# Perceiver attention on one core: softmax denominators from their own matmuls instead of ones packed into V's windows

## The chip, the cores and the metric

The kernel runs on one core of a Trainium2 chip. The metric is device time in microseconds (us) for one execution of the whole program; the reported time is the median of several runs. Engines are named as in the profile: PE is TensorE, DVE is VectorE, ACT is ScalarE, POOL is GpSimd, SP issues most of the transfers.

## The reference

Six layers with residuals run over `x` of 64 batches x 64 positions x 128 channels, each after a layer norm: a masked cross attention to a context of 128 keys with 2 heads, a single-head self attention, a feed-forward net with one expert per batch, a second cross attention (16 heads of 8), a block-causal self attention with a global token (16 heads of 8), and a top-2-of-8 mixture of experts. The change touches the fourth and fifth, whose core is

```
# L1_xattn: 64 queries, 128 keys      L1_attn: 64 queries, 65 keys (a global token first)
att = softmax(einsum('bhqd,bhkd->bhqk', Q, K) * SCALE (+ mask))     # 16 heads, head dim 8
out = einsum('bhqk,bhkd->bhqd', att, V)
return out.reshape(B, N, 128) @ Wo + bo
```

## The kernel before

Every engine has its own program; semaphores order them. The 4096 rows are 32 tiles of 128 rows (two batches). Layer 4 and layer 5 run as one stream of 64 turns, one tile of one layer per turn: 32 turns with 128 keys, called the first stage here, then 32 with 65 keys, the second. `run_turns` lays out the turns: some are written out, the middle of each stage is a loop. PE's loops are 12 passes of two turns in the first stage and 6 passes of four turns in the second. During the second stage the router of layer 6 runs beside the attention (`router_*`, `chosen_pair`, `addressed`), and after the last turn its remaining tiles drain; then the expert slots of layer 6 begin.

The turn is a software pipeline over tiles. In turn c PE does, in this order (`pe_turn`): the router's row transpose (L1641), the scores of tile c (`scores`, L1591; in the second stage a mask matmul L1585 first), the probability-weighted values of tile c-2 (`weighted`, L1612), the transpose of tile c+1's normalised rows (L1678), the transposed logits of tile c-1 in four parts (`turned_logits`, L1626), between these parts the output projection of tile c-3 (L1688), the router's logits and ranks (L1646, L1653 to L1657), the K and Q projections (L1699 to L1703) and the V projection (L1717).

DVE takes the maximum of the scores (L1297) and subtracts it (L1200), both straight from the score banks; PE's next `scores` waits for that subtraction. Then DVE normalises the weighted values, folds the finished row into running statistics (`bn_stats`, L1312), and does the router's choices. ACT copies projections out of PSUM and takes the exponentials (`exponential`, L811), in four parts with the other copies between. POOL normalises rows, spreads Q over head masks (L682) and adds the output to `x`.

`weighted` makes, per turn, 32 matmuls (64 records in the trace, as a float32 matmul shows as two), each with 32 stationary columns and 64 moving ones. Four neighbouring matmuls go to the four strips of 32 output partitions. The stationary operand is a window of 32 columns of `vm`. Before, a window of head m holds V in 8 columns and ones in 8 others (`HD * ((m + 2) % RH)`), so that one matmul gives a head's output and its denominator. The output bank `O_ps` therefore holds two halves in which outputs and denominators lie interleaved by head, and shifted against each other by 16 partitions. To sort them, ACT makes two masked copies (L883, into `nd4`), DVE merges them with the bank (L1303), takes the reciprocal (L1306), moves it by 16 partitions (`stream_shuffle`, L1316) and multiplies (L1318, into `oT4`). `weighted` of the next turn waits for the merge (`d_sorted`). The ones are put into `vm` by eight small memsets of POOL (L636) ahead of the first turn.

Of the kernel before, what the change touches and what calls it, by code (L numbers as in the profile page):

```python
# [15 lines left out]
P = 128  # L16
# [29 lines left out]
SKIP = 1e6  # L46
OUTS = 4
RK = (G + 1) * E
SWAP = list(range(RC // 2, RC)) + list(range(RC // 2))
VAR_AT, POW_AT, ROW_AT, RT_AT, PICK_AT, RANK_AT, TABLE_AT, SEND_AT = 7, 8, 9, 10, 13, 14, 14, 15  # L50
RT0 = 4
ROUTED = SEND_AT + TILES
# [20 lines left out]
def perceiver_kernel(nc, x, ctx, ctxT, mask, cols, rows, br, iota8, ident, headmask, sel2, qneg, e64, esel,  # L73
                     w_kv0, w_qkv0, w_o0, w_qkv1, w_r2, w_down2, w_up2, b_up2,
                     w_q4, w_k4, w_v4, w_o4, w_qkv5, w_o5, w_r6, w_gate6, w_up6, w_down6, b_down6, out):
    with ExitStack() as stack:
        def sb(name, shape, dt=F32):
            return stack.enter_context(nc.sbuf_tensor(name, shape, dt))

        def sem(name):  # L80
            return stack.enter_context(nc.semaphore(name))
# [33 lines left out]
        id_sb = sb("id_sb", [P, P])  # L115
        hm_sb = sb("hm_sb", [P, 2 * HP])
        hm4 = sb("hm4", [P, RH])
        halves = sb("halves", [P, 2])
        bv4c = sb("bv4c", [P, 2])
        sel2_sb = sb("sel2_sb", [2, P], BF16)  # L120
        qneg_sb = sb("qneg_sb", [P, P], BF16)
# [118 lines left out]
        qm = pairs("qm", [P, 2, RH, S])  # L240
        vm = pairs("vm", [P, RH * (2 * P + HD)])
        oT4 = pairs("oT4", [P, P])
        nd4 = pairs("nd4", [P, 2, P])
        rd4, rs4 = pairs("rd4", [P, P]), pairs("rs4", [P, P])
        ysb = sb("ysb", [P, 4, C + E + RK])
        T_ps = bank[0]
        A_ps, O_ps = bank[1]
# [64 lines left out]
        d_ctx, d_normed, d_turned, d_xT, d_proj, d_qk = (two("d_ctx"), sem("d_normed"), sem("d_turned"), sem("d_xT"),  # L312
                                                         sem("d_proj"), sem("d_qk"))
        d_v, d_qm, d_scores, d_nmx, d_sub = sem("d_v"), sem("d_qm"), sem("d_scores"), sem("d_nmx"), sem("d_sub")
        d_pT, d_pTs, d_o, d_on = sem("d_pT"), sem("d_pTs"), sem("d_o"), sem("d_on")
        d_halves, d_nd, d_sorted, d_rden, d_rs = sem("d_halves"), sem("d_nd"), sem("d_sorted"), sem("d_rden"), sem("d_rs")
        d_y, d_xb, d_upd, d_ys, d_vp = sem("d_y"), sem("d_xb"), sem("d_upd"), sem("d_ys"), sem("d_vp")
        d_ones, d_gtok, d_bq = sem("d_ones"), sem("d_gtok"), sem("d_bq")
        d_bvr, d_bvw, d_bo, d_centred = sem("d_bvr"), sem("d_bvw"), sem("d_bo"), sem("d_centred")
# [228 lines left out]
        def _(pool):  # L548
# [79 lines left out]
            for s in range(2):  # L628

                nc.gpsimd.memset(vm[s][:, :], 0.0).then_inc(d_ones, 1)  # L630
            pool.wait_ge(d_ones, 2)
            for s in range(2):
                for m in range(RH):
                    windows = vm[s][:, 2 * P * m:2 * P * (m + 1)].rearrange("p (w y) -> p w y", y=RC)
                    at = HD * ((m + 2) % RH)
                    nc.gpsimd.memset(windows[:, :, at:at + HD], 1.0).then_inc(d_ones, 1)  # L636
            pool.wait_ge(stat_rstd, stat_early(2) + 1)
            pool.wait_ge(d_bo, 1)

# [78 lines left out]
        def _(act):  # L718
# [82 lines left out]

            act.wait_ge(d_bq, 1)
            act.wait_ge(d_gtok, 2)
            act.wait_ge(d_ones, 2 + 2 * RH)
            act.wait_ge(d_halves, 2)

            def exponential(u, c, k, r):

# [44 lines left out]
            def act_turn(t, c, k):  # L853
                u = 2 * t + c
                if k is None:
                    router_rows(c - TILES)
                if alive(k, c + 1):
                    s, at = (c + 1) % 2, stage_of(k, c + 1)
                    act.wait_ge(d_turned, u + 2)
                    if at == 0:  # L860
                        nc.scalar.activation(xT[s][:, 0:P], A_ps[:, 0:P], ID).then_inc(d_xT, 1)  # L861
                    else:
                        nc.scalar.activation(xg[s][:, :, 1:KX], A_ps[:, 0:P].rearrange("p (b q) -> p b q", b=2),
                                             ID).then_inc(d_xT, 1)
                if alive(k, c - 1):
                    exponential(u, c, k, 0)
                projected(t, c, k)
                if alive(k, c + 1):
                    keys = KEYS[at]
                    act.wait_ge(d_proj, u + 2)  # L870
                    qT, kT = xT[s][:, 256:384], kT4[s][:, 0:2 * keys]
                    if at == 0:
                        nc.scalar.activation(qT, A_ps[:, 0:P], ID, bias=bq4s[:, 0:1], scale=SC4).then_inc(d_qk, 1)  # L873
                        nc.scalar.activation(kT, A_ps[:, P:P + 2 * keys], ID, bias=col(BK4)).then_inc(d_qk, 1)
                    else:
                        nc.scalar.activation(qT, A_ps[:, 0:P], ID, scale=SC5).then_inc(d_qk, 1)
                        nc.scalar.activation(kT, A_ps[:, P:P + 2 * keys], ID).then_inc(d_qk, 1)
                if alive(k, c - 2):
                    act.wait_ge(d_o, u - 1)
                    if alive(k, c - 4):  # L880
                        act.wait_ge(d_on, u - 3)
                    for i in range(2):
                        ins = nc.scalar.activation(nd4[c % 2][:, i, :], O_ps[:, (1 - i) * P:(2 - i) * P], ID,  # L883
                                                   scale=halves[:, 0:1])
                    ins.then_inc(d_nd, 1)
                if alive(k, c - 1):
                    exponential(u, c, k, 1)
                if alive(k, c - 1):
                    exponential(u, c, k, 2)
                if alive(k, c):  # L890

                    keys = KEYS[stage_of(k, c)]
                    act.wait_ge(d_vp, u + 1)
                    for h in range(2):
                        ins = nc.scalar.activation(
                            vm[c % 2][0:keys, :].rearrange("p (h x) -> p h x", x=2 * P + HD)[:, :, h * P:(h + 1) * P]
                            .rearrange("p h (g y) -> p h g y", y=RC)[:, :, :, 0:HD],
                            A_ps[0:keys, 0:2 * P].rearrange("p (g h y) -> p h g y", h=RH, y=2 * HD)[:, :, :, h * HD:(h + 1) * HD],
                            ID)
                    ins.then_inc(d_v, 1)  # L900
                if alive(k, c - 1):
                    exponential(u, c, k, 3)
# [28 lines left out]
        def _(dve):  # L931
# [252 lines left out]
            dve.wait_ge(stat_rstd, stat_early(2))  # L1184


            link(v.tensor_reduce(hm4[:, :], hm_sb[:, :].rearrange("p (r h) -> p h r", h=RH), AX_X, ADD))
            dve.wait_ge(d_bvw, 1)
            v.tensor_tensor(rows_sb[:, BO4, :], rows_sb[:, BO4, :], A_ps[:, 0:C], ADD).then_inc(d_bo, 1)

# [8 lines left out]
                dve.wait_ge(d_nmx, 2 * u + half + 1)  # L1199
                v.tensor_tensor(dst, scores, spread(top, keys), SUB).then_inc(d_sub, 1)  # L1200

            for i in range(2):
                v.tensor_tensor(halves[:, i:i + 1], hm4[:, 2 * i:2 * i + 1], hm4[:, 2 * i + 1:2 * i + 2], ADD).then_inc(d_halves, 1)
            dve.wait_ge(f_tables, 7)
            link(v.tensor_scalar(upper[:, :], upper_f[:, :], 0.0, None, ALU.is_gt))
            link(v.tensor_scalar(lower[:, :, :], lower[:, :, :], 0.0, None, ALU.is_ge))
# [84 lines left out]
            def dve_turn(t, c, k):  # L1291
# [7 lines left out]
                    shifted(u, c, k, 0)  # L1299
                    shifted(u, c, k, 1)  # L1300
                if alive(k, c - 2):
                    dve.wait_ge(d_nd, u - 1)
                    v.scalar_tensor_tensor(nd4[c % 2][:, :, :], O_ps[:, 0:2 * P].rearrange("p (h q) -> p h q", h=2),  # L1303
                                           halves[:, 1:2], nd4[c % 2][:, :, :], MUL, ADD).then_inc(d_sorted, 1)
                    dve.wait_ge(d_sorted, u - 1)
                    v.reciprocal(rd4[c % 2][:, :], nd4[c % 2][:, 0, :]).then_inc(d_rden, 1)  # L1306
                if alive(k, c - 4):
                    dve.wait_ge(d_upd, u - 3)
                    if k is not None:
                        dve.wait_ge(d_rden, u - 1)  # L1310
                    tile = u - 4 - stage_of(k, c - 4) * TILES
                    v.bn_stats(stats[:, bass.ds(tile * 6, 6)], xt(tile))  # L1312
                if alive(k, c - 2):
                    if k is None:
                        dve.wait_ge(d_rden, u - 1)
                    v.stream_shuffle(rs4[c % 2][:, :], rd4[c % 2][:, :], SWAP).then_inc(d_rs, 1)  # L1316
                    dve.wait_ge(d_rs, u - 1)
                    v.tensor_tensor(oT4[c % 2][:, :], nd4[c % 2][:, 1, :], rs4[c % 2][:, :], MUL).then_inc(d_on, 1)  # L1318
                if k is None:
                    router_choice(c - TILES)  # L1320

# [62 lines left out]
        def _(pe):  # L1384
# [211 lines left out]
            def weighted(u, c, k):  # L1596

                s, keys = c % 2, KEYS[stage_of(k, c - 2)]
                pe.wait_ge(d_pTs, RG * (u - 2) + RG)
                pe.wait_ge(d_v, u - 1)  # L1600
                if alive(k, c - 3):
                    pe.wait_ge(d_sorted, u - 2)
                if alive(k, c - 4):
                    pe.wait_ge(d_ys, u - 3)
                for half in range(2):
                    for b in range(2):
                        for i in range(2):
                            for g in range(RG):
                                j, h, m = g % 2 * RH + 2 * half + i, g // 2, 2 * half + i
                                strip = slice(g * RC, (g + 1) * RC)  # L1610
                                at = 2 * P * m + P * h + 2 * RC * b + RC * (g % 2)
                                ins = mm(O_ps[strip, half * P + b * S:half * P + (b + 1) * S], vm[s][0:keys, at:at + RC],  # L1612
                                         probsT[s][0:keys, j // 2, b, j % 2, h * S:(h + 1) * S],
                                         start=(half == 0 and b == 0 and i == 0), stop=(i == 1), skip_group_check=True)
                ins.then_inc(d_o, 1)

            def turned_logits(u, c, k, r):
# [227 lines left out]
```

## Time and profile before

| | |
|---|---|
| median of 3 runs | 1027.37 us (1026.32 to 1027.44) |
| the profiled execution | 1027.37 us, of which the span of its instructions is 1025.6 |
| PE busy | 830.7 us, 81% of the span |
| DVE busy | 779.0 us, 76% |
| ACT busy | 531.6 us, 52% |
| POOL busy | 488.8 us, 48% |
| mean granted TensorE clock | 0.927 of full speed |

The 64 turns lie between about 390 and 842 us. Shares over the whole span average over stages with different limits, so the turns are to be read by windows. Matmuls overlap: the time that one takes from the work behind it is the distance between starts, and not its duration.

### The profile page before, as it was taken

To read this page: it belongs to the slowest core of one execution; us is meant where nothing else is said; L and a number is where in the kernel's file an instruction comes from. 1 tells how busy PE (TensorE), PEld (TensorE's weight loads), DVE (VectorE), ACT (ScalarE), POOL (GpSimd) and SP (SyncE) were. 2 spreads that over 40 slices of the span, in tenths; PEclk is the share of its full clock that TensorE was granted. 3 is DMA by queue.
4 is the path that set the end of the run, shared out by engine and by line. 5 is a ranking of instruction groups with operands and counts; after the bars stand their busy time and mean duration, and the time that the engine had idled before them with its cause. 6 is when DMAs were issued, how large, how long until landed. Compare 5 with 4: busy or idle time off the path is not lost.

```text
span 1025.6 us, 31283 instructions
## 1 busy us (share of the span) xinstructions
PE 830.7 (81%) x11495; PEld 683.4 (67%) x11495; DVE 779.0 (76%) x2119; ACT 531.6 (52%) x1518; POOL 488.8 (48%) x649
## 2 busy tenths in 40 slices
PE   1599999977958896888888879999989962499990
PEld 1367777755735575777777768888878751399990
DVE  5869999855983654899999989778889985166664
ACT  1246666643532422556556546667778774244440
POOL 2666666642022224334333344444677757266661
PEclk9999999987957998999999989999999985699995
DMA  8000000005916500000000000000000001588866
GB/s 280 0 2 1 0 0 0 0 1 238 407 65 135 100 0 8 14 16 15 12 15 14 13 14 3 3 1 0 16 21 21 21 26 50 166 247 254 250 175 246
DMA packets 37485, 73.04 MB, mean 71 GB/s; under 512 B 9222, under 2 KB 22911, under 8 KB 37160
## 3 DMA queue, kind: packets, MB, share of 16 engines
q1 hardware_dynamic: 32872, 63.70, 20.1%
q0 software_dynamic: 4544, 8.47, 2.4%
q8 instruction: 38, 0.62, 0.3%
q14 instruction: 31, 0.25, 0.1%
HBM read 43.45 MB, written 33.29 MB: 75 GB/s over the span
## 4 chain that ended last, share of the span: by engine, by line
PE 33%; issue 24%; POOL 16%; DVE 16%; ACT 6%; DMA 2%; POOLq 1%; SPq 1%; DVEq 0%; ACTq 0%
POOL ys L709 7%; PE quad L1568 3%; PE quad L1470 3%; PE bank L1612 3%; PE quad L1591 3%; PE bank L1626 2%; POOL xs L656 2%; DVE big L1037 2%; PE bank L1561 2%; PE bank L1442 2%; PE quad L1473 2%; ACT nd L883 1%; ACT probsT L811 1%; POOL x_sb L691 1%; POOL rstd L555 1%
## 5 line engine op out<-in xcount | busy, mean ns | idle before, releaser
L1626 PE MATMUL bank<-id_sb,big 128*128 128x128 f32 (+1 forms) x1024 | 148.8, 279 | 16.8 <-ACT probsT L811 16.1
L682 POOL TENSOR_TENSOR qm<-xT,hm 128x512 f32<-128x512 f32 x64 | 66.5, 1039 | 196.0 <-ACT xT L873 131.6
L811 ACT ACTIVATE probsT<-bank 128x512 f32<-128x512 f32 (+1 forms) x256 | 146.4, 603 | 13.0 <-PE bank L1626 12.6
L1626 PEld LDWEIGHTS bank<-id_sb,big 128*128 128x128 f32 (+1 forms) x1024 | 115.9, 141 | 30.4 <-ACT probsT L811 22.5
L1297 DVE TENSOR_REDUCE sm<-quad 128x8 f32<-128x1024 f32 (+1 forms) x128 | 117.0, 956 | 23.9 <-PE quad L1591 22.2
L1200 DVE TENSOR_TENSOR big<-quad,sm 128x1024 f32<-128x1024 f32 (+1 forms) x128 | 116.6, 952 | 0.0
L709 POOL DMA_INDIRECT ys<-ysl,ys_row x78 | 76.5, 980 | 49.4 <-issue 33.2
L1591 PE MATMUL quad<-kT,qm 32*128 32x128 f32 (+1 forms) x2048 | 71.4, 276 | 22.7 <-DVE big L1200 18.7
L555 POOL TENSOR_TENSOR rstd<-st_v,neg_half 128x8 f32<-128x8 f32 (+1 forms) x12 | 30.4, 2531 | 122.5 <-DVE st_v L954 122.5
L1591 PEld LDWEIGHTS quad<-kT,qm 32*128 32x128 f32 x2048 | 64.9, 189 | 29.2 <-issue 25.1
L1356 DVE SCALAR_TENSOR_TENSOR big<-quad,ctx_sb,big 128x256 f32<-128x256 f32 x78 | 37.7, 484 | 58.7 <-ACT big L917 58.7
L1612 PE MATMUL bank<-probsT,vm 128*32 128x64 f32 (+1 forms) x4096 | 72.1, 222 | 4.3 <-issue 3.1
L1751 PE MATMUL quad<-xTs,ctx_sb 128*128 128x256 f32 x312 | 75.4, 385 | 0.0
L584 POOL TENSOR_TENSOR sm<-sm,neg_half 128x8 f32<-128x8 f32 x32 | 52.6, 1644 | 46.5 <-DVE sm L1007 46.5
L656 POOL DMA_INDIRECT xs<-rowbuf,xs_row x64 | 63.1, 986 | 16.8 <-issue 15.9
L1612 PEld LDWEIGHTS bank<-probsT,vm 128*32 128x32 f32 (+1 forms) x4096 | 61.3, 111 | 11.1 <-issue 3.8
L861 ACT ACTIVATE xT<-bank 128x128 f32<-128x128 f32 x32 | 8.9, 277 | 104.8 <-PE bank L1678 104.8
L1306 DVE RECIPROCAL rd<-nd 128x128 f32<-128x128 f32 x64 | 61.0, 953 | 2.2
L1751 PEld LDWEIGHTS quad<-xTs,ctx_sb 128*128 128x128 f32 x312 | 57.4, 194 | 6.4
L917 ACT ACTIVATE big<-quad,ctx_sb 128x256 f32<-128x256 f32 x78 | 37.0, 474 | 34.9 <-PE quad L1751 34.9
L1303 DVE SCALAR_TENSOR_TENSOR nd<-bank,halves,nd 128x256 f32<-128x256 f32 x64 | 30.6, 479 | 22.7 <-ACT nd L883 22.7
L1470 PE MATMUL quad<-wkv,xT 96*128 96x256 f32 x128 | 41.5, 453 | 3.4 <-ACT xT L727 3.4
(275 smaller groups left out, 2126.0 us busy)
## 6 DMA issues: line engine op xcount, KB each, us to landing
xs<-rowbuf SPq DMA_DIRECT2D x34, 520.0 KB, 6.3
ctx_sb<-wpack SPq DMA_DIRECT2D x39, 450.0 KB, 4.1
xr<-xs SPq DMA_DIRECT2D x39, 130.0 KB, 3.2
ctx_sb<-in_ctx SPq DMA_DIRECT2D x4, 768.0 KB, 8.0
ctxT_s<-in_ctxT SPq DMA_DIRECT2D x32, 96.0 KB, 1.9
x_sb<-in_x SPq DMA_DIRECT2D x4, 512.0 KB, 6.6
ctx_sb<-up_bias SPq DMA_DIRECT2D x4, 512.0 KB, 7.3
feat_T<-ys SPq DMA_DIRECT2D x4, 512.0 KB, 6.6
```

The lines of the kernel that those rows point to most:

```text
L656: nc.gpsimd.indirect_dma_start(xs, bass.IndirectOffsetOnAxis(ap=xs_row[g % 3][:, i:i + 1], axis=0), rowbuf[g % 3][:, i * ROW:(i + 1) * ROW ...
L682: nc.gpsimd.tensor_tensor(qm[s][:, :, :, :], xT[s][:, 256:384].rearrange("p (b q) -> p b q", b=2).unsqueeze(2).to_broadcast([P, 2, RH, S]) ...
L709: nc.gpsimd.indirect_dma_start(ys, bass.IndirectOffsetOnAxis(ap=ys_row[b][:, j:j + 1], axis=0), ysl[b][:, j, :], None, bounds_check=2 * SP ...
L811: nc.scalar.activation(pT[(c - 1) % 2][0:keys, r * 512:(r + 1) * 512], T_ps[r % 2][0:keys, :], EXP).then_inc(d_pTs, 1)
L1200: v.tensor_tensor(dst, scores, spread(top, keys), SUB).then_inc(d_sub, 1)
L1297: v.tensor_reduce(top, scores, AX_X, MAX).then_inc(d_nmx, 1)
L1306: v.reciprocal(rd4[c % 2][:, :], nd4[c % 2][:, 0, :]).then_inc(d_rden, 1)
L1470: mm(KV_ps[:, b, :], cnT[s][0:CC, b * M:(b + 1) * M], wkv0[:, :], start=True, stop=True)
L1591: ins = mm(quad[:, r, (2 * b + i) * keys:(2 * b + i + 1) * keys], qm[s][rows, b, 2 * i:2 * i + 2, :], kT4[s][rows, b * keys:(b + 1) * keys ...
L1612: ins = mm(O_ps[strip, half * P + b * S:half * P + (b + 1) * S], vm[s][0:keys, at:at + RC], probsT[s][0:keys, j // 2, b, j % 2, h * S:(h + ...
L1626: ins = nc.tensor.transpose(T_ps[r % 2][0:keys, m * P:(m + 1) * P], logits[:, m, :], ident_ap)
L1751: ins = mm(gu_ps(u, f)[:, i, :], wgu[u % NB][:, i, f, :], xTs[u % 2][:, :], start=True, stop=True)
```

## The change

The ones leave V's windows. A new constant `ones4` holds, for each head m of a strip, a block of 32 columns with ones in the 8 columns of that head. `weighted` runs two parts: part 0 multiplies the windows of V over all four heads m into the first 128 columns of `O_ps`, part 1 multiplies `ones4` over the same probabilities into the next 128 columns. Outputs and denominators then have the same layout. ACT's two masked copies, DVE's merge and the shuffle are gone; DVE takes the reciprocal straight from the bank and multiplies straight from the bank, one behind the other, and `bn_stats` comes after. Three waits move: DVE's reciprocal waits for `weighted` (`d_o`) and for the copy of the output projection of the same turn (`d_ys`), and the next `weighted` waits for the multiplication (`d_on`) instead of the merge.

```diff
-        halves = sb("halves", [P, 2])
+        ones4 = sb("ones4", [P, RH * (RC + HD)])
...
# POOL, ahead of the turns
-            pool.wait_ge(d_ones, 2)
-            for s in range(2):
-                for m in range(RH):
-                    windows = vm[s][:, 2 * P * m:2 * P * (m + 1)].rearrange("p (w y) -> p w y", y=RC)
-                    at = HD * ((m + 2) % RH)
-                    nc.gpsimd.memset(windows[:, :, at:at + HD], 1.0).then_inc(d_ones, 1)
+            nc.gpsimd.memset(ones4[:, :], 0.0).then_inc(d_ones, 1)
+            pool.wait_ge(d_ones, 3)
+            nc.gpsimd.memset(ones4[:, :].rearrange("p (h x) -> p h x", x=RC + HD)[:, :, 0:HD], 1.0).then_inc(d_ones, 1)
...
# ACT, act_turn, behind the copies of Q and K
-                if alive(k, c - 2):
-                    act.wait_ge(d_o, u - 1)
-                    if alive(k, c - 4):
-                        act.wait_ge(d_on, u - 3)
-                    for i in range(2):
-                        ins = nc.scalar.activation(nd4[c % 2][:, i, :], O_ps[:, (1 - i) * P:(2 - i) * P], ID,
-                                                   scale=halves[:, 0:1])
-                    ins.then_inc(d_nd, 1)
...
# DVE, dve_turn, behind the two subtractions
                 if alive(k, c - 2):
-                    dve.wait_ge(d_nd, u - 1)
-                    v.scalar_tensor_tensor(nd4[c % 2][:, :, :], O_ps[:, 0:2 * P].rearrange("p (h q) -> p h q", h=2),
-                                           halves[:, 1:2], nd4[c % 2][:, :, :], MUL, ADD).then_inc(d_sorted, 1)
-                    dve.wait_ge(d_sorted, u - 1)
-                    v.reciprocal(rd4[c % 2][:, :], nd4[c % 2][:, 0, :]).then_inc(d_rden, 1)
+
+                    dve.wait_ge(d_o, u - 1)
+                    if alive(k, c - 3):
+                        dve.wait_ge(d_ys, u - 2)
+                    v.reciprocal(rd4[c % 2][:, :], O_ps[:, P:2 * P]).then_inc(d_rden, 1)
+                    dve.wait_ge(d_rden, u - 1)
+                    v.tensor_tensor(oT4[c % 2][:, :], O_ps[:, 0:P], rd4[c % 2][:, :], MUL).then_inc(d_on, 1)
                 if alive(k, c - 4):
                     dve.wait_ge(d_upd, u - 3)
-                    if k is not None:
-                        dve.wait_ge(d_rden, u - 1)
                     tile = u - 4 - stage_of(k, c - 4) * TILES
                     v.bn_stats(stats[:, bass.ds(tile * 6, 6)], xt(tile))
-                if alive(k, c - 2):
-                    if k is None:
-                        dve.wait_ge(d_rden, u - 1)
-                    v.stream_shuffle(rs4[c % 2][:, :], rd4[c % 2][:, :], SWAP).then_inc(d_rs, 1)
-                    dve.wait_ge(d_rs, u - 1)
-                    v.tensor_tensor(oT4[c % 2][:, :], nd4[c % 2][:, 1, :], rs4[c % 2][:, :], MUL).then_inc(d_on, 1)
...
# PE, weighted
                 if alive(k, c - 3):
-                    pe.wait_ge(d_sorted, u - 2)
+                    pe.wait_ge(d_on, u - 2)
                 if alive(k, c - 4):
                     pe.wait_ge(d_ys, u - 3)
-                for half in range(2):
+                for part in range(2):
                     for b in range(2):
-                        for i in range(2):
+                        for m in range(RH):
                             for g in range(RG):
-                                j, h, m = g % 2 * RH + 2 * half + i, g // 2, 2 * half + i
+                                j, h = g % 2 * RH + m, g // 2
                                 strip = slice(g * RC, (g + 1) * RC)
                                 at = 2 * P * m + P * h + 2 * RC * b + RC * (g % 2)
-                                ins = mm(O_ps[strip, half * P + b * S:half * P + (b + 1) * S], vm[s][0:keys, at:at + RC],
+                                lhs = vm[s][0:keys, at:at + RC] if part == 0 else ones4[0:keys, m * RC:(m + 1) * RC]
+                                ins = mm(O_ps[strip, part * P + b * S:part * P + (b + 1) * S], lhs,
                                          probsT[s][0:keys, j // 2, b, j % 2, h * S:(h + 1) * S],
-                                         start=(half == 0 and b == 0 and i == 0), stop=(i == 1), skip_group_check=True)
+                                         start=(part == 0 and b == 0 and m == 0), stop=(m == RH - 1),
+                                         skip_group_check=True)
```

## Rows read from the trace of the kernel before

**Rows 1.** Windows: busy us (instructions) per engine, granted clock, DMA share, GB/s.

```profile
443.79:592.57 148.78, 126.36 (x2584) 108.53 (x2584) 141.25 (x211) 86.58 (x252) 53.97 (x103) 1.00 0.05 14
629.43:825.25 195.82, 180.12 (x3952) 157.75 (x3952) 166.48 (x482) 145.69 (x455) 116.47 (x184) 1.00 0.04 11
405.00:842.00 437.00, 382.56 (x8060) 332.15 (x8058) 387.74 (x848) 286.65 (x865) 212.50 (x352) 0.98 0.04 13
592.57:629.43 36.86, 30.65 (x623) 26.93 (x627) 33.51 (x60) 19.58 (x60) 17.71 (x28) 0.91 0.03 8
```

**Rows 2.** Groups of instructions, 443.79 to 592.57: busy us, mean ns, idle before.

```profile
L883 ACT ACTIVATE nd<-bank,halves 128x128 f32<-128x128 f32 x42 | 13.2, 373 | 0.0
```

**Rows 3.** The same view, 629.43 to 825.25.

```profile
L883 ACT ACTIVATE nd<-bank,halves 128x128 f32<-128x128 f32 x60 | 19.0, 377 | 0.0
```

**Rows 4.** PE's waits, 440 to 590: us in total, times, longest.

```profile
PE quad L1591 <- DVE big L1200: 16.2, 21, 0.9
PE bank L1626 <- ACT probsT L811: 6.2, 21, 0.3
```

**Rows 5.** Timeline, one first-stage turn: start, duration, engine, idle before and releaser.

```profile
486.33 1.17 PE L1591 MATMUL quad<-kT,qm 32*128 32x128 f32 x32 [0.87 <-DVE big L1200]
...
487.43 1.10 PE L1612 MATMUL bank<-probsT,vm 128*32 128x64 f32 x64
...
488.46 0.33 PE L1678 MATMUL bank<-id_sb,xn 128*128 128x128 f32 x1
...
488.56 2.35 DVE L1297 TENSOR_REDUCE sm<-quad 128x8 f32<-128x1024 f32 x2
...
490.46 0.47 ACT L874 ACTIVATE kT<-bank,cols_sb 128x256 f32<-128x256 f32 x1
...
490.83 2.35 DVE L1200 TENSOR_TENSOR big<-quad,sm 128x1024 f32<-128x1024 f32 x2
...
490.98 0.71 PE L1717 MATMUL bank<-wv,ctxT_s 96*128 96x128 f32 x4
...
493.09 0.47 DVE L1303 SCALAR_TENSOR_TENSOR nd<-bank,halves,nd 128x256 f32<-128x256 f32 x1
...
493.60 0.95 DVE L1306 RECIPROCAL rd<-nd 128x128 f32<-128x128 f32 x1
...
494.80 0.29 DVE L1312 BATCH_NORM_STATS2 stats<-x_sb  x1 [0.25 <-DVE rd L1306]
```

**Rows 6.** PE's waits, 640 to 820.

```profile
PE bank L1626 <- ACT probsT L811: 6.0, 27, 0.3
PE bank L1641 <- issue: 3.9, 19, 0.2
PE bank L1653 <- DVE r_m L1239: 2.8, 4, 0.9
```

**Rows 7.** Timeline, one second-stage turn with the router beside it.

```profile
653.46 1.01 PE L1591 MATMUL quad<-kT,qm 32*128 32x65 f32 x32
...
655.77 1.30 DVE L1200 TENSOR_TENSOR big<-quad,sm 128x520 f32<-128x520 f32 x2
...
656.73 0.27 ACT L851 ACTIVATE ysb<-bank 128x136 f32<-128x136 f32 x1
...
658.92 0.46 ACT L895 ACTIVATE vm<-bank 65x128 f32<-65x128 f32 x2
...
659.48 0.30 PE L1641 MATMUL bank<-id_sb,rx 128*128 128x128 f32 x1 [0.21 <-issue]
```

**Rows 8.** PE's waits over the whole span.

```profile
PE quad L1591 <- POOL qm L682: 3.9, 1, 3.9
...
PE bank L1612 <- issue: 3.1, 3, 2.0
PE bank L1688 <- DVE oT L1318: 2.9, 1, 2.9
```

**Rows 9.** Timeline of POOL ahead of the first turn.

```profile
386.95 0.76 POOL L636 MEMSET vm<- 128x64 f32 x8
```

More of the change, by code:

```diff
@@ L48 @@
 RK = (G + 1) * E
-SWAP = list(range(RC // 2, RC)) + list(range(RC // 2))
 VAR_AT, POW_AT, ROW_AT, RT_AT, PICK_AT, RANK_AT, TABLE_AT, SEND_AT = 7, 8, 9, 10, 13, 14, 14, 15
@@ L242, in perceiver_kernel @@
         oT4 = pairs("oT4", [P, P])
-        nd4 = pairs("nd4", [P, 2, P])
-        rd4, rs4 = pairs("rd4", [P, P]), pairs("rs4", [P, P])
+        rd4 = pairs("rd4", [P, P])
         ysb = sb("ysb", [P, 4, C + E + RK])
@@ L314, in perceiver_kernel @@
         d_v, d_qm, d_scores, d_nmx, d_sub = sem("d_v"), sem("d_qm"), sem("d_scores"), sem("d_nmx"), sem("d_sub")
-        d_pT, d_pTs, d_o, d_on = sem("d_pT"), sem("d_pTs"), sem("d_o"), sem("d_on")
-        d_halves, d_nd, d_sorted, d_rden, d_rs = sem("d_halves"), sem("d_nd"), sem("d_sorted"), sem("d_rden"), sem("d_rs")
+        d_pT, d_pTs, d_o, d_rden, d_on = sem("d_pT"), sem("d_pTs"), sem("d_o"), sem("d_rden"), sem("d_on")
         d_y, d_xb, d_upd, d_ys, d_vp = sem("d_y"), sem("d_xb"), sem("d_upd"), sem("d_ys"), sem("d_vp")
@@ L803, in _ @@
             act.wait_ge(d_gtok, 2)
-            act.wait_ge(d_ones, 2 + 2 * RH)
-            act.wait_ge(d_halves, 2)
+            act.wait_ge(d_ones, 4)
             def exponential(u, c, k, r):
@@ L1184, in _ @@
             dve.wait_ge(stat_rstd, stat_early(2))
-            link(v.tensor_reduce(hm4[:, :], hm_sb[:, :].rearrange("p (r h) -> p h r", h=RH), AX_X, ADD))
+            v.tensor_reduce(hm4[:, :], hm_sb[:, :].rearrange("p (r h) -> p h r", h=RH), AX_X, ADD)
             dve.wait_ge(d_bvw, 1)
@@ L1200, in shifted @@
                 v.tensor_tensor(dst, scores, spread(top, keys), SUB).then_inc(d_sub, 1)
-            for i in range(2):
-                v.tensor_tensor(halves[:, i:i + 1], hm4[:, 2 * i:2 * i + 1], hm4[:, 2 * i + 1:2 * i + 2], ADD).then_inc(d_halves, 1)
             dve.wait_ge(f_tables, 7)
@@ L1601, in weighted @@
                 if alive(k, c - 3):
-                    pe.wait_ge(d_sorted, u - 2)
+                    pe.wait_ge(d_on, u - 2)
                 if alive(k, c - 4):
                     pe.wait_ge(d_ys, u - 3)
-                for half in range(2):
+                for part in range(2):
                     for b in range(2):
-                        for i in range(2):
+                        for m in range(RH):
                             for g in range(RG):
-                                j, h, m = g % 2 * RH + 2 * half + i, g // 2, 2 * half + i
+                                j, h = g % 2 * RH + m, g // 2
                                 strip = slice(g * RC, (g + 1) * RC)
                                 at = 2 * P * m + P * h + 2 * RC * b + RC * (g % 2)
-                                ins = mm(O_ps[strip, half * P + b * S:half * P + (b + 1) * S], vm[s][0:keys, at:at + RC],
+                                lhs = vm[s][0:keys, at:at + RC] if part == 0 else ones4[0:keys, m * RC:(m + 1) * RC]
+                                ins = mm(O_ps[strip, part * P + b * S:part * P + (b + 1) * S], lhs,
                                          probsT[s][0:keys, j // 2, b, j % 2, h * S:(h + 1) * S],
-                                         start=(half == 0 and b == 0 and i == 0), stop=(i == 1), skip_group_check=True)
+                                         start=(part == 0 and b == 0 and m == 0), stop=(m == RH - 1),
+                                         skip_group_check=True)
                 ins.then_inc(d_o, 1)
```

## The prediction

> **What bounds the kernel now.** First I read busy time and clock in windows [rows 1]. The reader is to see that the 64 turns are two regimes. In the first stage's loop (443.79 to 592.57) DVE is busy 141.25 of 148.78 us and PE 126.36; in the second stage (629.43 to 825.25) PE is busy 180.12 of 195.82 and DVE 166.48. The clock is 1.00 in both, which is the 2.4 GHz level. ACT's masked copies, two a turn, count the turns: 42 are 21 turns [rows 2], 60 are 30 [rows 3]. So a first-stage turn takes 7.085 us with 6.02 of PE work, a second-stage turn 6.53 with 6.00.
>
> Then PE's waits, stage by stage. In the first stage PE loses 16.2 us to DVE's subtraction ahead of the scores and 6.2 to ACT's exponential ahead of the last transposes [rows 4]; together they are all of its idle time (148.78 less 126.36 is 22.4, or 1.07 a turn). In the second stage no wait on the subtraction is left; PE's waits are short ones, on the exponential (6.0), ahead of the router's transpose (3.9) and on the router's choice (2.8) [rows 6].
>
> Last, the timeline of a turn, for what stands behind what. In the first stage DVE starts the maximum at 488.56, although the scores had given way to `weighted` at 487.43 [rows 5]: DVE still had the merge, the reciprocal, the shuffle and the product of the turn before to do. DVE sets that loop, PE the other.
>
> **What the added matmuls cost.** `weighted` starts at 487.43 and the next matmul at 488.46 [rows 5]: 64 records in 1.03 us, 16.1 ns each. The added part has 64 records a turn of the same tile shapes, in the same order over the four strips, so I charge 1.03 us a turn, 65.9 us in 64 turns. It lies on PE's own queue, and nothing on that queue can hide it but time in which PE now waits. From below: the weight loads and matmuls can't vanish, but all idle time could, and between 405 and 842 that is 437.00 less 382.56, 54.4 us [rows 1]; the floor is then 65.9 - 54.4 = +11.5 us. From above, the added records might run as far apart as the score matmuls, 32 records from 486.33 to 487.43, 34 ns each [rows 5]; that is a rival below. I take 16.1, the row of the same shape.
>
> **What it takes off.** ACT loses its two copies, 13.2 us in 21 turns [rows 2] and 19.0 in 30 [rows 3], about 0.63 a turn. They stand between the copy of K and the exponential that frees PE's last transposes, so that exponential can start when the copy of K ends, at 490.93, and has until the V projection, which starts at 490.98 and takes 0.71, is through [rows 5]. The wait on the exponential should go in both stages. DVE loses the merge (0.47) and the shuffle; the reciprocal (0.95) and the product stay. The trace has no reciprocal that reads the bank. From below its price is the same 0.95; for what the bank may add, the merge reads 256 columns of that bank in 0.47 us, 1.9 ns a column, against the 7.4 that the reciprocal spends on one of its 128 columns [rows 5], so I keep 0.95, and at most 0.47 for the product. DVE's turn in the first stage is then 2.35 + 2.35 + 0.95 + 0.25 (the gap behind the reciprocal) + 0.47 + 0.29 = 6.7 us at most.
>
> **First stage.** PE needs 6.02 + 1.03 = 7.05 us, DVE 6.7: PE becomes the bound, and the time that DVE gives back is eaten. 21 turns of 7.05 are 148.0, 0.8 less than now. I add about 0.1 a turn for edges that the wait on DVE covers today, such as a loop's branch on PE: **+1 us**. The new wait of `weighted` for the product: counted from the scores, the subtraction ends at about 1.2 + 2.35 + 2.35 = 5.9, the product by 7.6; the next `weighted` comes at 7.05 + 1.10 = 8.15. Half a microsecond covers it; each 0.1 beyond would cost 2 us in 21 turns.
>
> **Second stage.** 30 turns at 1.03 are +30.9. Regained: the wait on the exponential, 6.0 in 180 us, 6.4 in the window; and the wait on the router's choice, 2.8, since DVE has less to do and longer turns to do it in. Not regained: the wait ahead of the router's transpose. It ends when ACT's copy of V ends (658.92 + 0.46, PE starts at 659.48 [rows 7]), and with the last transposes moved up by 0.3 and ACT's copy of V by about as much, it stays. 30.9 - 6.4 - 2.8 = **+21.7 us**. The new wait of DVE for the output projection's copy: that copy ends at 657.00, 3.54 after the scores at 653.46, and comes 1.03 later, at 4.6; the subtraction ends at 657.07, 3.6 after them [rows 7]. So DVE will stand about 1 us in each of these turns, with the reciprocal, the product, `bn_stats` and the router's choices queued behind. The product is through by 4.6 + 0.95 + 0.25 + 0.47 = 6.3; PE needs it at about 7.2 + 0.95 = 8.2. Cost nothing, with 1.9 us of cover.
>
> **The rest.** 13 turns lie outside these windows: +13.4 us. Idle time there is 54.4 - 22.4 - 15.7 = 16.3. Of it 3.1 are PE waiting for its own instructions inside `weighted`, which stays. The 3.9 before the scores at the change of stages, a chain DVE, POOL, PE [rows 8], should shrink by 2.3: DVE gets to that chain earlier and PE later. Of the 2.9 at the last output projection [rows 8], 1.7 go with the copies, merge and shuffle ahead of it. Of the other 6.4, short waits of the kinds that go elsewhere, I take 6. Sum +3.4. The window around the change of stages has a granted clock of 0.91 [rows 1]; with a shorter wait there I take 1 us back. The eight small memsets on POOL's way to the first turn (0.76 [rows 9]) become two: -0.5.
>
> **Sum.** 1 + 21.7 + 3.4 - 1 - 0.5 = +24.6. The profiled execution took 1027.37 us, 1025.6 of it span, and is the median of the runs shown; so 1027.4 + 24.6 = **1052 us**, 2.4% slower.
>
> **Rivals.** *The added work is hidden* (faster). The place is `weighted`. If its added records overlapped with those before them and cost x a turn, the first stage would gain until DVE's 6.7 bounds it, and the sum falls by about 61 us for each microsecond of x: it is zero at x = 1.03 - 24.6/61 = 0.63, under 10 ns a record. At 0.4 the time would be about 1014. For it speaks that DVE and ACT really lose 0.8 and 0.63 us a turn; against it that these are the same shapes at 16.1 ns on an engine that is already busy 92% of the second stage [rows 1]. Chance 0.07, of which 0.05 faster, 0.02 the same.
>
> *The added records don't pack* (slower still). At the scores' 34 ns they cost 2.2 us a turn, and 61 turns' worth of the 1.17 more gives +71, so 1123. Against it: same strips, same order. Chance 0.04. The Trainium skill has a rule in this direction, in "TensorE: Matmul & The Clock Gate", section "Back-to-back issue gap": for up to 64 moving columns, starts never come closer than about 25 ns. As an estimate from that page the addition would be 1.6 us a turn and the time about 1087. The trace doesn't agree: 16.1 ns between starts in this kernel, where four strips take turns.
>
> *PE runs out of instructions.* PE's code for a turn grows by 64 loads and 64 matmuls. In `weighted` it has waited for instructions three times, once for 2.0 us [rows 8], all ahead of the loops. If the longer loop bodies met that wait once per pass, 18 passes at 2.0 add 36: 1088. Against it: in both loop windows PE's waits show none of it, and today's four-turn body is already longer than the new two-turn one; only the new four-turn body (6 passes, +12) is without precedent. Chance 0.05.
>
> **Numbers.** The forecast has 0.84. Its own ends: +11.5 if every idle moment is used (1039), and +41 if PE regains only the wait on the subtraction, half of the rest's 16.3 and nothing else (65.9 - 16.2 - 8.2; 1069). These also hold the four-turn part of the last rival, so the range is 1039 to 1069. A difference under 0.2%, 2 us, would not be told from none. Slower by more: 0.84 + 0.04 + 0.05 = 0.93; the same 0.02; faster 0.05.
>
> **What would show it.** `weighted` with 128 records in about 2.06 us between its start and the next matmul. PE's wait on the subtraction gone in the first stage, turns of 7.1 us, PE near 99% busy, DVE now waiting for scores. Second-stage turns near 7.25, the wait on the exponential gone, the one ahead of the router's transpose still there, DVE standing before the reciprocal. I am wrong if a new wait of PE on the product shows, if first-stage turns are shorter than 7.0, or if `weighted` takes clearly less or more than 2.06.

## The result and the profile after

The median went from 1026.84 us (1022.21 to 1027.44) to 1051.82 us (1049.25 to 1054.66), four runs each: a ratio of 1.0251, 95% interval 1.0217 to 1.0286. The profiled execution took 1048.23 us, 20.9 more than that of before, with a span of 1046.4; all comparisons of traces below are between these two, so about 4 of the 25 us between the medians lie in no trace. The total is where the forecast put it, but two of its three parts are not: their errors are of opposite sign, so the agreement is partly luck.

The page after (busy us, share, instructions; then the packets, MB and share of the queue that brings the engines their own code; before, that queue had 38 packets, 0.62 MB):

```profile
span 1046.4 us, 39111 instructions
PE 879.2 (84%) x15591; PEld 742.8 (71%) x15591; DVE 738.0 (71%) x1925; ACT 501.4 (48%) x1390; POOL 489.0 (47%) x643
...
q8 instruction: 49, 0.80, 0.3%
...
L1289 DVE RECIPROCAL rd<-bank 128x128 f32<-128x128 f32 x64 | 61.0, 953 | 43.6 <-ACT ysb L844 43.1
```

PE is busy 48.5 us longer, DVE 41.0 less, ACT 30.2 less. The reciprocal from the bank takes 953 ns, as it took from SBUF.

Windows of after, cut at starts of score matmuls, in the columns of [rows 1]. In order: the 22 turns of the first stage's loop behind its first pass; the 8 written-out turns around the change of stages; the first pass of the four-turn loop; its five later passes; then two neighbouring turns inside that first pass.

```profile
436.87:583.52 146.65, 146.40 (x4114) 132.41 (x4115) 131.29 (x152) 79.35 (x221) 57.70 (x110) 1.00 0.05 15
583.52:643.25 59.73, 53.11 (x1519) 47.68 (x1521) 42.24 (x74) 28.79 (x85) 25.21 (x42) 1.00 0.03 9
643.25:676.80 33.55, 30.61 (x788) 28.09 (x788) 17.75 (x39) 15.43 (x49) 13.17 (x23) 0.90 0.01 3
676.80:815.70 138.90, 134.61 (x3924) 123.53 (x3924) 103.77 (x289) 91.53 (x274) 81.66 (x130) 1.00 0.04 12
...
658.10:665.29 7.19, 6.91 (x206) 6.32 (x206) 3.97 (x7) 4.03 (x14) 2.75 (x6) 1.00 0.01 2
665.29:676.80 11.51, 10.18 (x198) 9.48 (x198) 5.51 (x15) 3.86 (x12) 3.06 (x6) 0.70 0.02 4
```

In the first stage's loop a turn now takes 6.67 us (7.08 before, 155.76 for the same 22 turns) and PE has almost no idle time left (0.25 us in all). In the later passes of the other loop a turn takes 6.95 (6.63). The big losses are elsewhere. Set beside the trace of before, turn for turn by the starts of the score matmuls:

| turns | before us | after us | difference |
|---|---|---|---|
| 0 to 5 (written out, first pass of the two-turn loop) | 42.30 | 43.91 | +1.6 |
| 6 to 27 (its later passes) | 155.76 | 146.65 | -9.1 |
| 28 to 35 (written out) | 54.51 | 59.73 | +5.2 |
| 36 to 39 (first pass of the four-turn loop) | 25.88 | 33.55 | +7.7 |
| 40 to 59 (its later passes) | 132.64 | 138.90 | +6.3 |
| 60 to 62 (written out) | 19.65 | 26.42 | +6.8 |

The 42 turns that repeat code gained 2.8 us together; the 21 turns (to the start of the last) whose code PE meets for the first time lost 21.3. Ahead of turn 0, 1.6 us were won; behind turn 62, 4.0 lost.

PE's waits after, whole span (us in total, times, longest):

```profile
PE bank L1590 <- issue: 15.6, 16, 1.3
...
PE bank L1620 <- issue: 3.9, 19, 0.2
...
PE quad L1568 <- POOL qm L676: 1.8, 1, 1.8
...
PE bank L1667 <- DVE oT L1291: 1.6, 1, 1.6
...
PE bank L1605 <- ACT probsT L804: 0.2, 1, 0.2
```

The wait on the exponential is gone [rows 4, 6], and so is the one on the subtraction between 440 and 590, where PE shows no wait at all. What grew is the wait inside `weighted` that the profile puts down to no other engine (`issue`), read here as PE waiting for its own instructions: 3.1 us in 3 times [rows 8] became 15.6 in 16. All of them lie in written-out turns and first passes. PE's timeline in such a turn:

```profile
665.29 1.03 PE L1568 MATMUL quad<-kT,qm 32*128 32x65 f32 x32
666.25 1.09 PE L1590 MATMUL bank<-probsT,vm 65*32 65x64 f32 x60
668.67 0.25 PE L1590 MATMUL bank<-probsT,vm 65*32 65x64 f32 x2 [1.33 <-issue]
...
670.43 1.06 PE L1605 MATMUL bank<-id_sb,big 128*65 128x128 f32 x4
...
673.00 1.92 PE L1605 MATMUL bank<-id_sb,big 128*65 128x128 f32 x8
```

PE stops for 1.33 us after 60 of 128 records. Behind that stop the eight transposes take 1.92 us, where in the turn before the same eight took 1.04 (at 662.66); the window of this turn shows a granted clock of 0.70, a mean over a stretch of which part ran at the lower of the two levels (1.2 GHz), and 11.51 us against 7.19 for the turn before it. Last, a first-stage turn:

```profile
490.23 1.17 PE L1568 MATMUL quad<-kT,qm 32*128 32x128 f32 x32
...
491.34 1.10 PE L1590 MATMUL bank<-probsT,vm 128*32 128x64 f32 x64
...
491.46 2.36 DVE L1280 TENSOR_REDUCE sm<-quad 128x8 f32<-128x1024 f32 x2 [0.70 <-PE quad L1568]
...
492.25 1.08 PE L1590 MATMUL bank<-probsT,ones 128*32 128x64 f32 x64
...
493.26 0.33 PE L1657 MATMUL bank<-id_sb,xn 128*128 128x128 f32 x1
...
495.78 0.71 PE L1696 MATMUL bank<-wv,ctxT_s 96*128 96x128 f32 x4
496.33 0.60 PE L1605 MATMUL bank<-id_sb,big 128*128 128x128 f32 x4
496.86 1.17 PE L1568 MATMUL quad<-kT,qm 32*128 32x128 f32 x32
```

From one part to the next, 64 records take 0.91 us, 14.2 ns each on average; the second part with the change to the next shape takes 1.01. And it is DVE that waits now, 0.70 us for the scores.

### The profile page after: what moved, and what is told of

Same layout as the page of the kernel before. It is cut to its first block, busy times and chain, and to the rows that moved or that the text cites. A ratio compares the mean times of both kernels' runs of the same rounds, so it can differ in the third digit from the quotient of the medians.

```text
span 1046.4 us, 39111 instructions
## 1 busy us (share of the span) xinstructions
PE 879.2 (84%) x15591; PEld 742.8 (71%) x15591; DVE 738.0 (71%) x1925; ACT 501.4 (48%) x1390; POOL 489.0 (47%) x643
## 4 chain that ended last, share of the span: by engine, by line
PE 31%; issue 28%; POOL 22%; DVE 12%; DMA 2%; ACT 2%; POOLq 1%; SPq 0%; DVEq 0%; ACTq 0%
POOL ys L703 6%; POOL xs L650 4%; PE bank L1590 3%; PE quad L1545 3%; PE quad L1447 3%; PE bank L1605 3%; POOL x_sb L685 2%; PE bank L1538 2%; DVE big L1022 2%; POOL x_sb L669 2%; PE bank L1419 2%; PE quad L1568 2%; POOL xn L664 2%; PE quad L1450 2%; POOL rstd L552 1%
## 5 line engine op out<-in xcount | busy, mean ns | idle before, releaser
L1605 PEld LDWEIGHTS bank<-id_sb,big 128*128 128x128 f32 (+1 forms) x1024 | 118.4, 143 | 3.2 <-issue 0.9
L1289 DVE RECIPROCAL rd<-bank 128x128 f32<-128x128 f32 x64 | 61.0, 953 | 43.6 <-ACT ysb L844 43.1
L1590 PE MATMUL bank<-probsT,ones 128*32 128x64 f32 (+1 forms) x4096 | 72.9, 220 | 11.2 <-issue 11.2
L1590 PEld LDWEIGHTS bank<-probsT,ones 128*32 128x32 f32 (+1 forms) x4096 | 64.0, 110 | 12.9 <-issue 12.9
```

The lines of the kernel that those rows point to most:

```text
L1289: v.reciprocal(rd4[c % 2][:, :], O_ps[:, P:2 * P]).then_inc(d_rden, 1)
L1590: ins = mm(O_ps[strip, part * P + b * S:part * P + (b + 1) * S], lhs, probsT[s][0:keys, j // 2, b, j % 2, h * S:(h + 1) * S], start=(part ...
L1605: ins = nc.tensor.transpose(T_ps[r % 2][0:keys, m * P:(m + 1) * P], logits[:, m, :], ident_ap)
```

## The experiments

The theory that the two traces suggest, A in the expectations: an added matmul costs the PE time of its columns; inside the loops DVE's and ACT's relief pays for it, and the loss sits in code that PE runs for the first time, where it waits for instructions. Each expectation names the rivals that its run tells A from. Each was run beside the kernel before on the same chip (1024.24 us for the first four, 1023.94 for the last three, 1026.84 beside after); these three differ by 3 us, and so may medians taken beside different ones. For the turns of the table above, from the profiles:

| kernel | median us | 42 later-pass turns | 21 first-time turns | code packets |
|---|---|---|---|---|
| before | 1024 to 1027 | 288.40 | 142.34 | 38 |
| after | 1051.82 | 285.55 | 163.61 | 49 |
| e1, half the records | 1036.18 | 284.89 | 151.79 | 44 |
| e2, a quarter of the added work of e1 | 991.51 | 259.72 | 132.40 | 39 |
| e3, added work without relief | 1077.27 | 305.13 | 172.20 | 49 |
| e7, one pass of 16 bits | 997.07 | 260.61 | 138.46 | 41 |

**e1: the same columns in half as many records.** The denominators of both batches of a tile come from one matmul of 128 columns.

```diff
-                for part in range(2):
-                    for b in range(2):
-                        for m in range(RH):
-                            for g in range(RG):
...
+                for m in range(RH):
+                    for g in range(RG):
+                        j, h = g % 2 * RH + m, g // 2
+                        strip = slice(g * RC, (g + 1) * RC)
+                        ins = mm(O_ps[strip, P:2 * P].rearrange("p (b q) -> p b q", b=2), ones4[0:keys, m * RC:(m + 1) * RC],
+                                 probsT[s][0:keys, j // 2, :, j % 2, h * S:(h + 1) * S],
+                                 start=False, stop=(m == RH - 1), skip_group_check=True)
```

> The changed kernel, but the denominators are made for both batches at once: 16 matmuls of 128 moving columns a turn instead of 32 of 64, so the same columns with half as many added records (32 a turn). Theory A (the added matmuls cost PE their columns, about 0.92 us a turn, and in turns that PE runs for the first time, straight-line code and first passes of loops, it waits for instructions): the loops stay at 6.67 us (first stage) and 6.95 (second) a turn, PE's waits for instructions inside the weighted values fall from 15.6 us to under 6, and the time falls by 14 to 20, to 1032 to 1038. Theory B (the loss is PE work alone): no change, 1049 to 1054. Theory C (records, not columns, set the price of the added matmuls): the loops drop as well, by up to 0.4 us a turn, and the time goes to about 1017.

Measured: 1036.18 us (1032.41 to 1037.43), ratio 1.0115 (1.0098 to 1.0132). PE's timeline, then its waits:

```profile
514.10 1.06 PE L1595 MATMUL bank<-probsT,ones 128*32 128x128 f32 x32
515.09 0.33 PE L1661 MATMUL bank<-id_sb,xn 128*128 128x128 f32 x1
```

```profile
PE bank L1595 <- issue: 3.6, 5, 1.3
...
PE bank L1588 <- issue: 0.5, 1, 0.5
```

The added part takes 0.99 us here and 1.01 in after, with 32 records instead of 64: its columns set its price, and not the number of its records. The later-pass turns are as long as in after (-0.7 us); the 21 first-time turns are 11.8 shorter and the waits for instructions 11.5 less (15.6 to 4.1). The order of the waits between engines is that of after, so it doesn't explain the 15.6 us between the two medians (14 by the ratios) either. A's figure holds, and neither rival's does.

**e2: the relief nearly alone.** Against e1, the sum over one head of a strip serves for its four heads, with 4 matmuls of 128 columns a turn; this kernel leaves three heads' own sums out, so its output is not the reference's.

```diff
-                for m in range(RH):
+                for m in range(1):
...
-                        ins = mm(O_ps[strip, P:2 * P].rearrange("p (b q) -> p b q", b=2), ones4[0:keys, m * RC:(m + 1) * RC],
+                        ins = mm(O_ps[strip, P:2 * P].rearrange("p (b q) -> p b q", b=2), ones_sq4[0:keys, 0:RC],
```

> The changed kernel almost without the added matmuls: one head's sum stands for the denominators of all four heads of a strip (the output is therefore another one), 4 matmuls of 128 columns a turn instead of 32 of 64. What remains is the relief of ACT and DVE. Theory A: first-stage turns 6.2 to 6.4 us (DVE or the loop scores, maximum, subtraction), second-stage turns about 6.3, no waits for instructions; in all 1000, some 27 below the kernel before. Theory B, with the prediction's numbers (first stage bound by PE at 6.02 + 0.2 and DVE at 6.7): first-stage turns 6.7, in all about 1012.

Measured: 991.51 us (988.08 to 995.54), ratio 0.9688 (0.9660 to 0.9717); lower than A's figure. The window of the 20 later-pass turns of the second stage:

```profile
641.18:766.42 125.24, 121.02 (x2804) 107.84 (x2804) 101.53 (x290) 91.16 (x273) 82.52 (x130) 1.00 0.04 13
```

That is 6.26 us a turn; in the first stage it is 6.11 (134.48 for 22), and not the 6.7 of rival B. What left DVE and ACT is worth 0.68 us a turn in the 42 later-pass turns (28.7) and 0.47 in the others (9.9), net of the eight added records that this kernel still has.

**e3: the added work alone.** The kernel before, and behind its `weighted` 32 more matmuls of 64 columns over the same probabilities into columns of the bank that nothing reads.

```diff
+                for b in range(2):
+                    for m in range(RH):
+                        for g in range(RG):
+                            j, h = g % 2 * RH + m, g // 2
+                            strip = slice(g * RC, (g + 1) * RC)
+                            ins = mm(O_ps[strip, 512 - S:512], ones4[0:keys, m * RC:(m + 1) * RC],
+                                     probsT[s][0:keys, j // 2, b, j % 2, h * S:(h + 1) * S],
+                                     start=False, stop=(m == RH - 1), skip_group_check=True)
```

> The kernel before with the 32 added matmuls a turn alone, into columns of the output bank that nobody reads; the masked copies, the merge and the shuffle stay. Theory A: the first stage hardly moves (PE at 5.75 + 0.92 with the wait on ACT stays under DVE's 7.08), second-stage loop turns 6.53 + 0.9 = 7.4 to 7.5, and PE waits for instructions as in the changed kernel, some 15 us; in all 1065 to 1075. Theory B (1.03 us of PE a turn, no instruction waits): +3 in the first stage, +31 in the second, +10 elsewhere, 1071, but with instruction waits as few as before (3 us).

Measured: 1077.27 us (1075.51 to 1080.64), ratio 1.0506 (1.0489 to 1.0524), a little above A. PE's waits:

```profile
PE bank L1622 <- issue: 9.2, 10, 1.4
...
PE bank L1614 <- issue: 4.0, 4, 1.2
```

A first-stage later-pass turn grew by 0.10 us only (157.90 for 22, against 155.76): there PE waited for DVE and the work fell into that wait. The 20 of the second stage grew by 0.73 each (147.23 against 132.64), and the 21 first-time turns by 1.42 each, with 13.2 us of waits for instructions in all, where rival B had about 3. So with no relief at all the first-time turns pay more than the 0.89 us that the added part costs PE. Relief and addition apart give -32.7 and +53.0, together +20.3; the change gave +25.

**e4, e5, e6: PE's two loops written out.** The loops' passes become straight code on PE alone: of after (e4), of before (e5, the control) and of e1 (e6). The computation is the same.

```diff
-            with eng.Fori(0, (LAST - FIRST) // 2) as t:
+            for t in range((LAST - FIRST) // 2):
                 for c in range(FIRST, FIRST + 2):
                     slot(t, c, 0)
...
-                with eng.Fori(TILES // 2, TILES // 2 + (LAST - FIRST) // 2, G // 2) as t:
+                for t in range(TILES // 2, TILES // 2 + (LAST - FIRST) // 2, G // 2):
```

> The changed kernel with PE's two loops of turns written out, the same instructions in the same order, no other edit. Theory A (code that PE runs for the first time comes in too slowly for 128 more instructions a turn): every turn now takes what the first passes take, 7.6 to 8 us, the 42 turns that were later passes lose 0.9 us each, PE's waits for instructions rise from 15.6 to 45 or more, and the time to 1080 to 1095. Theory B: no change, 1049 to 1054, or a little less without branches.

> The kernel before with PE's two loops of turns written out, the control for the written-out changed kernel. There PE got through 187 records a turn in 7.64 us (first stage), 24.5 a us. The kernel before has 123 a turn in the first stage and 132 in the second. Theory A (written-out code is supplied at some 24.5 records a us): 5.0 and 5.4 us, under the turns of 7.08 and 6.5, so no change, within 4 us of the kernel before. Rival (written-out code costs by itself, a jump, a page or a clock, whatever its length): +30 or more, as in the changed kernel written out.

> The kernel with the denominators of both batches in one matmul, PE's loops written out. 155 records a turn in the first stage and 164 in the second; at 24.5 a us that is 6.3 and 6.7 us, just under the 6.65 and 6.9 of its loops. Theory A: 0 to 15 us above its looped form, 1036 to 1051. Rival (written-out code costs by itself): +50, 1086.

Measured: e4 1102.13 us (1099.00 to 1107.20), ratio 1.0771 (1.0738 to 1.0804); e5 1031.29 (1028.26 to 1047.24), 1.0084 (1.0047 to 1.0121); e6 1053.26 (1048.95 to 1059.63), 1.0300 (1.0256 to 1.0344). So writing out costs 50 us with 64 added records a turn, 17 with 32 and 7 with none, by the medians. PE's waits for instructions in e4, and its window of 22 first-stage turns:

```profile
PE bank L1595 <- issue: 37.5, 41, 1.5
...
PE bank L1610 <- issue: 3.0, 5, 0.8
...
PE bank L1662 <- issue: 2.1, 2, 1.2
```

```profile
419.16:587.75 168.59, 151.31 (x4116) 133.55 (x4115) 132.32 (x154) 80.73 (x221) 57.90 (x111) 1.00 0.06 16
```

In e5 and in e6 the waits are these:

```profile
PE bank L1617 <- issue: 3.0, 3, 1.4
PE bank L1631 <- issue: 1.8, 2, 1.1
```

```profile
PE bank L1600 <- issue: 8.6, 13, 1.2
PE bank L1593 <- issue: 5.5, 6, 1.1
```

The same first-stage turn that takes 6.67 us in a later pass takes 7.66 in straight code; that of before takes 7.09 against 7.08 (155.95 and 155.76 for 22). This carries theory A, and not the rivals, but A missed in size: e4 is above A's range, though its waits (42.6 us in these lines) stay under A's 45, and e5 and e6 are slightly above theirs. In the traces e5's 42 turns of the table are no longer than before's (288.29 us), so its 7 us lie elsewhere and stay open; e6's are 23 longer than e1's (308.06), and its 21 others 6 shorter (145.48).

**e7: the denominators from 16 bits.** If columns and instructions are the price, fewer of both should pay. The upper halves of the float32 probabilities are read as bfloat16, so that a matmul is one record instead of two; the sums are those of truncated probabilities, with the mean loss corrected by a factor in the product. The matmuls are those of e1 with other operands.

```diff
-        ones4 = sb("ones4", [P, RH * (RC + HD)])
+        ones4 = sb("ones4", [P, RH * (RC + HD)], BF16)
...
-                    v.tensor_tensor(oT4[c % 2][:, :], O_ps[:, 0:P], rd4[c % 2][:, :], MUL).then_inc(d_on, 1)
+                    v.scalar_tensor_tensor(oT4[c % 2][:, :], O_ps[:, 0:P], 1.0 - 0.7213 / 256, rd4[c % 2][:, :], MUL, MUL).then_inc(d_on, 1)
...
+                hi = pT[s][:, :].bitcast(BF16).rearrange("p (r b i q t) -> p r b i q t", r=RG, b=2, i=2, t=2)
...
+                                 hi[0:keys, j // 2, :, j % 2, h * S:(h + 1) * S, 1]
```

> A version meant to beat both: the denominators of both batches at once, from the upper 16 bits of the float32 probabilities read in place as bf16, against ones in bf16, so that a matmul is one record of one pass; the mean loss of the cut, 0.28%, is taken out in the product. The denominators change by some 0.03% thereby. 16 added records a turn instead of 64. Theory A: some 0.25 us of PE a turn, first-stage turns 6.1 to 6.2, second-stage 6.3 to 6.4, no waits for instructions beyond those of the kernel before; in all 990 to 1000, some 27 to 33 us below the kernel before. Rival (16-bit matmuls between float32 ones drain PE, or 4-byte steps slow the moving operand): 1005 or more.

Measured: 997.07 us (992.72 to 1001.38), ratio 0.9745 (0.9700 to 0.9789): faster than both kernels. PE's timeline, and its waits:

```profile
517.95 0.41 PE L1596 MATMUL bank<-probsT,ones 128*32 128x128 bf16 x16
518.29 0.33 PE L1662 MATMUL bank<-id_sb,xn 128*128 128x128 f32 x1
```

```profile
PE bank L1596 <- issue: 3.1, 3, 1.4
...
PE bank L1589 <- issue: 1.1, 1, 1.1
```

The added part costs 0.34 us in place of 1.01, a later-pass turn 6.2 us (260.61 for 42), and the waits are 4.2, where the expectation had no more than before's 3.1.

Not tried: taking away DVE's new wait for the output projection's copy, since the two engines would then read one bank together.

## Why the prediction came out as it did

**What bounds the kernel: right.** e2 and e3 are the two halves of that reading: with little on PE, later-pass turns fall by 0.97 us in the first stage and by 0.37 in the second; with work on PE alone, a first-stage turn takes nearly all of it into the wait on the subtraction (+0.10). DVE's 6.7 us, given as at most, is too high as a bound: e2's first-stage turns take 6.11, and DVE is busy for 5.97 of after's 6.67 (131.29 in 22 turns).

**The unit price, 1.03 us: 0.14 too high.** `weighted` takes 1.92 us now (491.34 to 493.26) and took 1.03, so the added part costs 0.89. The row that the price was read from ended at a matmul of another shape, and so held that change once; the second part adds no second change. In 64 turns this is 9 us. That the records could lie 25 ns apart, the estimate by the page "TensorE: Matmul & The Clock Gate" of the Trainium skill, section "Back-to-back issue gap", fell: 14.2 ns on average, by the trace.

**What it takes off: right.** The wait on the exponential and the one on the subtraction went, the reciprocal's price stayed. The wait of `weighted` for the product never shows. DVE stands before the reciprocal as expected, between 650 and 840 for 1.2 us a time:

```profile
DVE rd L1289 <- ACT ysb L844: 25.2, 21, 3.7
```

**First stage: forecast +1, measured -8.8** (148.78 to 140.02 for the same 21 turns). The step that failed is "PE needs 6.02 + 1.03 = 7.05 us". The 6.02 was PE's busy time, and before the change part of it was the ends of matmuls ahead of two waits a turn, time in which nothing stood behind them. With the waits gone these ends lie under the next matmuls: by 0.16 us at 496.33 and 0.07 at 496.86 in the turn shown. So the busy time of a turn rose by 0.64 us (132.38 to 146.40 in 22 turns), not by 0.89, and the bound is 6.67. The prediction named first-stage turns shorter than 7.0 as a sign of being wrong, and they are.

**Second stage: forecast +21.7, measured +23.7** (195.82 to 219.51), but not as 0.72 in each of 30 turns: 0.31 in each of the 20 later-pass turns (+6.3), and +17.4 in the ten others. In the 20, PE's idle time fell from 11.4 to 4.3 us and its busy time rose by 0.67 us a turn, so the same term was too high here; in the ten, waits for instructions came that the sum did not hold.

**The rest: forecast +1.9, measured +5.9.** The waits it listed came out near their forecast (at the change of stages 3.9 to 1.8, at the last output projection 2.9 to 1.6). The step that failed is "3.1 are PE waiting for its own instructions inside `weighted`, which stays". It went to 15.6, partly in this part, partly in the second stage.

**The rival "PE runs out of instructions", given 0.05,** was the right mechanism in another place. It was thought of as once per pass of a loop, and the later passes show none. It needs code that PE has not run before, and 22 turns are such code: 64 less the 48 in loops, and one copy of each loop body (2 + 4). In the 21 of them that the table holds, relief is worth -9.9 and the addition +31.2 against e2, where in the 42 later passes these are -28.7 and +25.8; 11.8 of the 31.2 comes with the count of records alone (e1).

The code packets confirm the place. The change adds 64 loads and 64 matmuls to a turn, in 22 turns of code 2816 instructions, and 11 more packets (38 to 49): 256 instructions in each. With all 64 turns written out it is 8192 instructions and 32 packets (81 in e5, 113 in e4); e1's half gives 16 (97 in e6). So each line of code is brought once, and a later pass brings nothing. The windows of after show it directly: in the two of later passes (436.87 to 583.52 and 676.80 to 815.70) the queue has no packet; in turns 28 to 35 and in turns 36 to 39 it has

```profile
q8 instruction: 12, 0.20, 1.3%
...
q8 instruction: 6, 0.10, 1.2%
```

The Trainium skill has this size of packet ("Runtime: NRT & Kernel Launch", section "Instruction fetch mechanics": refills of 16 KiB, 256 instructions), and the trace agrees. The same section takes the cost of crossing into the next block for mostly hidden, and says that kernels prefer full unrolling where possible. The runs differ on both: PE's waits grow with the code that is new, and writing out cost 50 us (e4).

How much comes through can be read from the written-out kernels, where PE waits for instructions in every first-stage turn of the stretch (e4) or in about half of them (e6): in e4 8231 loads and matmuls in 168.59 us, 49 a microsecond, in e6 310 a turn in 7.04 us, 44. Why the two differ isn't shown. A later-pass turn of after asks for 374 in 6.67 us, 56 a microsecond, more than that; one of before for 246 in 7.08, 35.

**What stays open.** The waits grew by 12.5 us and the first-time turns lost 21.3. Waits alone can make such a loss: e4's 22 first-stage turns, at a granted clock of 1.00, are 21.9 us longer than after's 22 later passes, and in 17.3 of these PE stands:

```profile
PE bank L1595 <- issue: 13.9, 17, 1.3
PE bank L1610 <- issue: 2.5, 4, 0.8
PE bank L1662 <- issue: 0.9, 1, 0.9
```

In two turns of after a stretch at the lower clock follows the wait and costs more than it: 11.51 us against 7.19 with a wait of 1.33, and 11.05 against 6.86 with one of 1.14. But before had such stretches too, in other turns. In the table's four rows of first-time turns its granted clock is 0.91, 0.94, 1.00 and 1.00, and after's is 0.96, 1.00, 0.90 and 0.87; by these figures that is, as an estimate, 14 us at the lower level against 17. So the lower clock moved from the first two of these rows to the last two, and turns 28 to 35 lost 5.2 us without it. How the 21.3 divide between the waits, that clock and plain PE work wasn't tried apart.

So the forecast of 1052 was met by a first stage about 10 us better than its sum, and a second stage and a rest 6 us worse. The profiled execution ends 4 us below the forecast; that the median lies on it is luck.

## What to carry to other kernels

Price added matmuls from the distance between starts inside a run of the same shape, and don't take an engine's busy time as its floor where waits break it up. Count the instructions of a turn as well: in code that ran for the first time, PE here got 44 to 49 a microsecond, so a change that packs more short matmuls into the same time may wait for none of them in a loop's later passes and be dear outside them. Here fewer, wider matmuls were the cheaper form of the same columns (15.6 us between after and e1), and the cheapest was the one with a single record a matmul (e7, on truncated probabilities).

## What the runs showed of the hardware

- Float32 records of 32 stationary and 64 moving columns, taking turns over four strips, start 14.2 ns apart on average; with 128 moving columns 31 ns (0.99 us for 32, to the next shape). In bfloat16, 16 of 128 columns take 0.34 us to the next shape, 21 ns each.
- PE's own code comes in packets of 256 instructions, once for a line of code: later passes of bodies of two and four turns (about 750 and 1570 loads and matmuls) brought no packet, and no wait for instructions shows in their `weighted`.
- In code run for the first time PE stood for up to 1.5 us at a time (e4), and the granted clock of two turns with such a stop was 0.70 and 0.69, against 1.00 in the turns beside them. It did not always fall: e4's window of 22 first-stage turns has stops of up to 1.3 us and a clock of 1.00.
- DVE's reciprocal of 128x128 takes 0.95 us from PSUM as from SBUF.
